# Attention's value products of some units cut into two halves of columns, with a maxima product between them

### What is the reference?

```python
x = L0_attn_x                                   # 4 x 1024 x 128
x = x + 0.5 * ffn(layernorm(x), ...)            # 8 experts, top 2
x = x + attention(layernorm(x), ...)            # 16 heads of 8, causal
x = x + 0.5 * ffn(layernorm(x), ...)

scores = jnp.einsum('bhsd,bhtd->bhst', q, k) / scale
scores = jnp.where(causal, scores, -jnp.inf)
weights = jax.nn.softmax(scores, axis=-1)
ctx = jnp.einsum('bhst,bhtd->bhsd', weights, v)
```

### What was edited?

In units with two maxima, the value products that go with them are made in two halves of their columns where they are over 256 queries wide: one half where the whole was, behind the second score product, and the other behind the second maxima product. Five places (group, unit) keep the whole product, and so do the last step and units with fewer maxima or narrower value products. By the widths of the units, the value products in question are those of units 4 to 8, made in units 6 to 10, all 512 queries wide; less the five places in each batch and the last step, 55 value products of 192 are halved. The semaphore that tells of a finished value product is raised by the second half. `start` is given with the first half alone.

```diff
-                def values(par, n, u):
+                def values(par, n, u, part=None):
...
                     q = q0 - hf * HALF
+                    c0, c1 = 0, w
+                    if part is not None:
+                        c0, c1 = (0, w // 2) if part == 0 else (w // 2, w)
                     for h in range(HS):
-                        i = nc.tensor.matmul(o_bank[VW * h:VW * h + VW, q:q + w],
-                                             vs[par][:, kb, h, :], pt[u % PTS][:, h, 0:w],
-                                             start=u in (0, SECOND), stop=u in (SECOND - 1, NU - 1))
-                    i.then_inc(pv_done, 1)
+                        i = nc.tensor.matmul(o_bank[VW * h:VW * h + VW, q + c0:q + c1],
+                                             vs[par][:, kb, h, :], pt[u % PTS][:, h, c0:c1],
+                                             start=u in (0, SECOND) and part != 1, stop=u in (SECOND - 1, NU - 1))
+                    if part != 0:
+                        i.then_inc(pv_done, 1)
+
+                WHOLE_AT = {(0, 6), (1, 6), (1, 7), (1, 8), (2, 7)}
...
-                            if pair == 1:
-                                if u >= LAG:
-                                    values(par, n, u - LAG)
-                                elif not first:
-                                    values(1 - par, n - 1, NU - LAG + u)
+                            vp, vn, vu = (par, n, u - LAG) if u >= LAG else (1 - par, n - 1, NU - LAG + u)
+                            halves = more and m1 - m0 == 2 and unit_queries(vu)[1] > 256 and (g, u) not in WHOLE_AT
+                            if pair == 1 and (u >= LAG or not first):
+                                values(vp, vn, vu, 0 if halves else None)
                             if more and m0 + pair < m1:
                                 slot_free(("max", m0 + pair), n, more, first)
                                 maxima(ng, nb, m0 + pair, SLOT["max", m0 + pair])
+                            if pair == 1 and halves and (u >= LAG or not first):
+                                values(vp, vn, vu, 1)
```

### What did one profiled run look like?

The page is one execution under the profiler, slowest core; times in us unless marked ns, Lnnn a source line. Parts: engine busy times, 40 slices in busy tenths (PEclk is TensorE's granted clock), DMA queues, the critical chain, the costliest instruction groups (busy, mean ns, idle before and its releaser), DMA issues. The chain is left out here.

```text
span 1019.2 us, 18079 instructions
## 1 busy us (share of the span) xinstructions
PE 820.8 (81%) x6599; PEld 445.0 (44%) x6599; DVE 601.6 (59%) x1237; ACT 523.0 (51%) x841; POOL 489.3 (48%) x686
## 2 busy tenths in 40 slices
PE   8469999963878888988878888888888509999990
PEld 7437877841223223332323323333232307787780
DVE  7931121223788878887778888778774423234235
ACT  6323243342347766787566877566766303433330
POOL 6047456415755552665477432662125552545453
PEclk9769999996669999999799999999999758999995
DMA  7215576531454161531533415241202124423236
GB/s 201 81 27 151 146 195 171 150 113 40 148 139 137 31 193 34 167 89 30 174 86 96 138 31 158 79 113 56 58 8 89 48 66 149 136 78 101 74 138 232
DMA packets 96186, 110.81 MB, mean 109 GB/s; under 512 B 12280, under 2 KB 68764, under 8 KB 96105
## 3 DMA queue, kind: packets, MB, share of 16 engines
q1 hardware_dynamic: 84968, 89.25, 29.9%
q0 software_dynamic: 9216, 17.98, 6.8%
q10 hardware_dynamic: 1920, 2.51, 0.7%
HBM read 57.86 MB, written 52.89 MB: 109 GB/s over the span
## 5 line engine op out<-in xcount | busy, mean ns | idle before, releaser
L1907 DVE TENSOR_REDUCE m_blk<-banks 128x8 f32<-128x1024 f32 (+1 forms) x320 | 348.3, 1114 | 63.8 <-PE banks L1511 51.7
L1828 ACT ACTIVATE pt<-banks 128x1024 f32<-128x1024 f32 (+3 forms) x384 | 300.4, 811 | 136.5 <-PE banks L1495 134.2
L1543 PE MATMUL banks<-pt,vs 128*32 128x512 f32 (+3 forms) x1536 | 171.2, 519 | 7.2 <-POOL pt L2256 3.8
L1495 PE MATMUL banks<-qb,kp 64*128 64x512 bf16 (+3 forms) x768 | 129.1, 342 | 50.1 <-DVE m_blk L1907 46.2
L2256 POOL TENSOR_SCALAR_AFFINE_SELECT pt<-pt 128x512 f32<-128x512 f32 x128 | 81.5, 637 | 176.9 <-ACT pt L1828 176.6
L1511 PE MATMUL banks<-kp,qa 64*128 64x128 bf16 (+4 forms) x1152 | 123.3, 288 | 20.8 <-ACT pt L1828 11.7
L849 POOL DMA_INDIRECT xe<-xn_rows,slot_tok x80 | 79.9, 999 | 94.2 <-PE banks L1190 37.2
L675 POOL DMA_INDIRECT y_tab<-ys,ids x70 | 68.0, 972 | 81.3 <-DVE ys L635 64.2
L1106 ACT ACTIVATE he<-banks,b_up 128x512 f32<-128x512 f32 (+1 forms) x96 | 57.9, 616 | 90.0 <-PE banks L1190 89.6
L1511 PEld LDWEIGHTS banks<-kp,qa 48*128 48x128 bf16 (+1 forms) x1152 | 45.5, 97 | 127.6 <-ACT pt L1828 87.2
L585 ACT ACTIVATE hT<-banks,bfc 128x512 f32<-128x512 f32 (+1 forms) x96 | 56.2, 615 | 84.8 <-DVE bfc L607 48.8
(11 more groups left out here) (344 smaller groups left out, 1127.5 us busy)
## 6 DMA issues: line engine op xcount, KB each, us to landing
bucket<-zero SPq DMA_DIRECT2D x16, 660.0 KB, 5.6
qb<-q_stack SPq DMA_DIRECT2D x32, 192.0 KB, 3.5
qa<-q_stack SPq DMA_DIRECT2D x30, 192.0 KB, 3.6
kp<-k_stack SPq DMA_DIRECT2D x30, 192.0 KB, 4.2
q_stack<-qp SPq DMA_DIRECT2D x18, 256.0 KB
k_stack<-kq SPq DMA_DIRECT2D x18, 256.0 KB
y_slots<-ye SPq DMA_DIRECT2D x16, 256.0 KB, 2.5
mid<-x SPq DMA_DIRECT2D x8, 512.0 KB, 3.4
```

The lines of the kernel that those rows point to most:

```text
L1495: i = nc.tensor.matmul(ring[SLOT["score", 2 * u + pair]][:, s, 0:w], kp[g][rows_s, pair, kb * P:(kb + 1) * P], qb[par][rows_s, pair, q0:q0 ...
L1543: i = nc.tensor.matmul(o_bank[VW * h:VW * h + VW, q:q + w], vs[par][:, kb, h, :], pt[u % PTS][:, h, 0:w], start=u in (0, SECOND), stop=u i ...
L1828: nc.scalar.activation(pt[u % PTS][:, 2 * pair:2 * pair + 2, 0:w], ring[SLOT["score", 2 * u + pair]][:, :, 0:w], ACT.Exp, scale=SCALE).the ...
L1907: nc.vector.tensor_reduce(dst, ring[slot][:, :, 0:blocks * P].rearrange("p s (j k) -> p s j k", k=P), AX.X, ALU.max).then_inc(m_done, 1)
```

### What were the times without the change?

| what | value |
|---|---|
| median of the timed runs | 1020.65 us |
| profiled execution, and its span | 1020.99 us, 1019.2 us |
| granted TensorE clock, mean of the span | 0.905 |
| 300 to 420 us: busy TensorE, VectorE, ScalarE; clock | 102.21, 97.60, 86.14 of 120 us; 1.00 |
| 420 to 550 us | 110.48, 105.38, 91.23 of 130 us; 0.95 |
| 550 to 680 us | 110.77, 106.77, 91.80 of 130 us; 0.97 |
| 680 to 800 us | 100.19, 81.81, 81.00 of 120 us; 0.94 |
| 300 to 800 us, TensorE's scores (L1495) waiting for a reduction (L1907) | 45.0 us in 96 waits |
| 300 to 800 us, a reduction (L1907) waiting for maxima (L1511) | 48.7 us in 85 waits |

### What was expected?

The prediction took a closed TensorE-VectorE chain as the bound where no other work is in the way. Gains of 3.9, 1.8 and 1.0 us less 2.5 us made 4.2 us; it forecast 1016.6 us, range 1013.2 to 1020.4.

### Did it help?

The edit saved 1.2% of the run time.

| | before | after |
|---|---|---|
| median of 7 runs each, in turns on the same chip | 1020.65 us | 1008.96 us |
| lowest and highest | 1014.33 and 1022.65 us | 1003.92 and 1011.56 us |
| profiled execution, and its span | 1020.99 us, 1019.2 us | 1008.96 us, 1007.1 us |

The ratio is 0.9881, with a 95% interval of 0.9856 to 0.9906: the kernel is 11.7 us faster. The prediction had 4.0 us (1020.65 to 1016.6; its own terms add up to 4.2 us).

A forecast was written before the change was run, and what follows sets the result against it.

The forecast's parts named there:

- the cost of a half: Value product on TensorE: each half costs 0.64 us like a 256-query product, so two add 0.21 us to the whole's 1.07.
- The chain and its new length: TensorE and VectorE, second score to next second score: 3.03 us a unit falls to about 2.6 us, reduction 0.43 us earlier.
- the sum of a fourth step: Fourth steps: units 6 to 8 gain 0.43 us each, unit 9 about 0.2 us, unit 10 loses 0.21 us; about 1.3 us.
- The charge for busy places: Units with a projection behind the maxima, or unit 10: the second half loses 0.21 us; about 12 places, 2.5 us.
- the side on which the prediction feared a loss: TensorE in attention: denser work dips its clock more often, or most units are TensorE-bound; about 1023 us, slower given 0.08.

### Why was the prediction wrong: the mechanism was right, the places where it pays and the cost of a half were not?

**The main cause of the outcome.** The order of TensorE's work closed a chain with VectorE: second score, value product, second maxima, their reduction, next second score, 3.03 us a unit. With half of the value product behind the maxima it takes 2.60 us. That the gain comes from the place of the second half was shown by two kernels: with both halves where the whole had stood, the time stayed the same (ratio 0.9999, interval 0.9977 to 1.0021); with the whole product behind the maxima it came to 0.9958, and a clean fourth step gained 0.24 us where the halves give it 1.4 us. The changed kernel has 0.9881.

**The chain and its new length: right; the sum of a fourth step: right by two errors that cancel.** The prediction had 3.03 us going to about 2.6 us; the timeline after has 2.61 and 2.60 us. It had about 1.3 us for a fourth step with units 6 to 10 together (3 x 0.43 + 0.2 - 0.21); at the full clock the fourth steps of the first three batches are 1.39, 1.33 and 1.35 us shorter, 4.1 us in all. Unit by unit it is not as forecast: unit 6 was to gain 0.43 us and loses 0.24 us, and unit 10 was to lose 0.21 us and gains 0.42 us.

**The charge for busy places: the step that failed.** The prediction took a half at 0.64 us, the length of one 256-query product from start to end, and so 0.21 us more for two halves than for a whole. It charged this at about 12 places, 2.5 us, and came to a gain of only 0.3 us outside the fourth steps. Cut in place, two halves take the time of the whole: 1.07 us for all sixteen instructions, and units 0.00 to 0.01 us longer. The Trainium skill ("TensorE: Matmul & The Clock Gate", ⑤ NX overlap) says that the drain of one matmul overlaps the fill of the next, so that a stream costs its columns and only an isolated matmul shows its full latency; the traces agree: the two halves end to end take the 1.07 us of the whole. Apart, with the maxima between them, each half takes 0.58 us from its start to the next product's start (656.16 to 656.74, 657.05 to 657.63) against 1.00 us for the whole (661.35 to 662.35 before), so 0.16 us more. The losses that the units show are of that size, 0.14 to 0.18 us in unit 9 of the second and third steps of the batches with side work, and 0.14 us in unit 10 of two first steps. Larger ones stand in unit 6, the first one halved: the next first score comes after the second half, and the earlier reduction pays only in unit 7. Outside the second steps, where unit 9 only loses, all are outweighed within the steps. This table has the units, each the time from its first score to that of the next unit, where both kernels ran it at the full clock and clear of a low stretch, after minus before, in us:

| steps | unit 0 | 6 | 7 | 8 | 9 | 10 | sum over four batches |
|---|---|---|---|---|---|---|---|
| first, batches 2 and 3 | 0.00 | 0.00 | +0.05 | -0.08 | -0.35 | +0.14 | -1.7 |
| second, batches 2 and 3 | -0.57 | 0.00 | 0.00 | 0.00 | +0.18 | 0.00 | -1.3 |
| third, batches 2 and 3 | 0.00 | +0.48 | -0.67 | 0.00 | +0.14 | -0.17 | -1.4, and +2.0 for the stop |
| fourth, batches 2 and 3 | -0.13 | +0.24 | -0.43 | -0.48 | -0.25 | -0.42 | -4.1 |

The sums together are 6.5 us less, and 8.5 us without a stop of 2.0 us that is told below. Units right behind a stretch at 1.2 GHz are left out, as they make up lost time; with them the sum would be 4.7 us (175 of the 192 units, means of two traces each), so the 6.5 us hang on this choice. Of the 8.5 us, 4.4 us lie outside the fourth steps, where the prediction had 0.3 us. That nothing is gained where VectorE works without a gap, and that unit 10 loses, was carried over from single units to all steps; the units show that the first and third steps have one or two units each in which the chain binds.

**A gain that was not in the sum at all.** The second steps of batches 2 to 4 start with a unit that is 0.57 us shorter, 1.7 us in all, though its own value product is whole. Behind the maxima of the first step VectorE has the moments of the batch to make, and these delay the first reduction of the second step. In the third batch the last reduction of the first step (L1912, after: L1919) starts 1.45 us behind the first score of unit 11 before (574.91 against 573.46) and 0.88 us after (569.51 against 568.63), and all of VectorE's work behind it moves up by the same 0.57 us. Timelines before and after, that reduction and the first maxima reduction of the next step:

```profile
574.91 0.32 DVE L1912 TENSOR_REDUCE m_of<-m_blk 128x16 f32<-128x160 f32 x1
...
577.79 1.81 DVE L1907 TENSOR_REDUCE m_blk<-banks 128x6 f32<-128x768 f32 x2
```

```profile
569.51 0.32 DVE L1919 TENSOR_REDUCE m_of<-m_blk 128x16 f32<-128x160 f32 x1
...
572.40 1.81 DVE L1914 TENSOR_REDUCE m_blk<-banks 128x6 f32<-128x768 f32 x2
```

**A wait that was not in the sum either.** The prediction put the transfers at nothing. In the third step of the first batch they cost 2.0 us: the last unit takes 3.60 us instead of 1.59 us. The row maxima of the next step make a round trip through memory, and the next step's first score waits for it. Before, the last of them landed 28.25 us into the step (379.30 us), and that score came 0.56 us later. With the change TensorE's own work of the step ends 0.96 us earlier, but the maxima land 29.77 us into it (379.89 us), 1.52 us later, and the score follows 0.09 us behind them: 0.96 + 1.52 - 0.56 + 0.09 = 2.0 us of wait. The low clock right behind it made the next three units another 1.7 us longer. Their store takes 4.24 us from issue to landing instead of 3.02 us. In both traces it lands about 0.17 us behind the last of the key loads that SyncE issued ahead of it (376.36 behind 376.19 us before, 376.99 behind 376.83 us after), and SyncE issued the first of these loads, for queries and keys, 20.80 us into the step instead of 19.36 us, after a wait for the stores of the next batch's keys. Why those stores end later stays open. In all six traces in which that unit is longer than before, by 0.12 to 2.25 us, the score follows the last landing by the same 0.09 us, and in the other four by 0.32 to 2.23 us.

**The clock: the side on which the prediction feared a loss.** It held that denser work might make TensorE's clock fall more often. In attention the time at 1.2 GHz was 44.1 and 43.9 us in two traces before and 30.6 and 29.9 us in two traces after. The whole of attention is 10.0 us shorter, the units at the full clock account for 6.5 us, and the other 3.5 us stand in units that one of the kernels or both ran at the low clock or right behind it. What such a drop costs can be read from two traces of the kernel before: the third step of the second batch had one of 10.2 us in the first trace and none in the second, and was 2.6 us shorter there. Whether the shorter low-clock time belongs to the change is not settled. It repeated in both traces, but with halves in the fourth steps alone it was 55.2 us, and the guess that the halves in the third steps shorten it there was refuted: with the third steps as before they had 3.4 us of it, as in the changed kernel, and that kernel was as fast (ratio 0.9885, interval 0.9817 to 0.9953).

**What is left.** The timed 11.7 us (9.6 to 14.7) and the 10.0 us of attention agree within the interval. Halves in the fourth steps alone gave 2.4 us and halves in all the others 5.3 us, together 7.7 us, with intervals of about 3 us to each side; the gap to 11.7 us is no more than their scatter allows, and what would fill it wasn't shown. Shown are 6.5 us of the 10.0 us of attention, unit by unit; that the shorter time at the low clock comes from the change was not shown. The stop of TensorE for 2 us in the third step of the first batch is no matter of the number of instructions: the kernel that has both halves in the place of the whole has as many and doesn't stop. The Trainium skill ("Runtime: NRT & Kernel Launch", Instruction fetch mechanics) tells of stalls in which the sequencer has to fetch a page of code behind a taken branch; this stop is not one, for the packets of the instruction queue stand at 370.11 and 382.52 us, and none in the stop.

### What carries over to other kernels?

Where an engine waits for the result of its own earlier work through a second engine, a long product between the two can be cut: as much ahead as another wait needs to be filled, the rest behind. Take the cost of a cut from start-to-start times in the timeline and not from the length of a short instruction, and look at every kind of step for units in which the chain binds, and not at the cleanest one alone. Look as well at what does not move up with the shortened chain: a round trip through memory that had 0.56 us to spare became a wait of 2.0 us. When executions of one kernel scatter by 1%, compare traces unit by unit at the full clock and away from stretches at the low one, where the same code repeats to 0.01 us.

### What did the runs show of the hardware?

Two halves of a value product directly behind each other take the time of the whole (1.07 us), and 0.16 us more when another product stands between them.

The code ahead of attention is the same in all ten traces, and yet its first score starts between 278.9 and 287.1 us. The earliest start came with the lower mean clock: a granted clock of 0.83 in the 278.86 us ahead of it, and 0.86 in the 286.63 us of the first trace. So the mean clock doesn't tell the time of that part. In the two traces of the kernel before this part differs by 7.8 us and the whole span by 7.2 us, so here it is all of the difference; executions of that kernel scatter from 1013.7 to 1026.7 us, and of the others no trace tells where.

A stop of TensorE of 1.94 us was followed by a stretch with a granted clock of 0.52, which made the first three units of the next step 1.7 us longer (1.6 us in the second trace of the changed kernel). The Trainium skill ("TensorE: Matmul & The Clock Gate", What's actually happening) says that the low clock is the default and that activity lifts it. These two drops agree with it, but a stop alone doesn't bring one: with halves in all but the fourth steps TensorE stopped for 2.18 us at the same place, and the granted clock behind it was 1.00 (384 to 392 us).

A store of 12 KB, issued behind four loads of 192 KB each, took 4.24 us to land and landed 0.17 us behind the last of them; in the kernel before it was 3.02 us, and again 0.17 us.
